# Slot numbers and scores of a routed-experts kernel: read from six small loads instead of copies on GpSimd, with two engines' loops written out

### What does this kernel compute?

```python
logits = x @ w_router.T
_, top_idx = jax.lax.top_k(logits, 1)
scores = sigmoid(logits) * one_hot(top_idx)
masked = scores.T[:, :, None] * x[None]            # per expert, its tokens times their score
gate, up = split(einsum('eth,ehf->etf', masked, gate_up_proj))
expert_out = einsum('etf,efh->eth', up * silu(gate), down_proj)
shared = (silu(x @ w_gate.T) * (x @ w_up.T)) @ w_down.T
out = x + attention(x) + shared + expert_out.sum(0)
```

### What does the change do?

Six transfers on SyncE's queue fetch row number and score of all 48 slot tiles, eight tiles each, into `slot_info`, which lies over the place of `same_expert` (and what follows it). They are issued among and behind the first four row loads. The scatters, ScalarE and VectorE read `slot_info` in place. GpSimd's copies and the waits for them are gone. The loops of ScalarE and VectorE over the pairs, which had ten pairs written out, then two rounds of six, then the last steps, are written out in full.

```diff
+        slot_info = nc.alloc_sbuf_tensor_at("slot_info", [P, NS, 2], F32, offset=top[0])
-        ids = sb("ids", [P, NS], U32)
-        slot_score = sb("slot_score", [P, NY, 2])
...
-            for p in range(10):
-                step(p, p % 2, (p - 2) // NY)
-                if between:
-                    between(p)
-            with eng.Fori(0, (NP - 12) // 6) as i:
-                for k in range(6):
-                    step(6 * i + 10 + k, k % 2, 6 // NY * i + (8 + k) // NY, (8 + k) % NY)
-            for p in range(NP - 2, NP + 2):
-                step(p, p % 2, (p - 2) // NY)
-                drain(p)
+            for p in range(NP + 2):
+                step(p, p % 2)
+                if between:
+                    between(p)
+                if p >= NP - 2:
+                    drain(p)
...
+            def load_info(n):
+                first = n * INFO * P
+                sp.dma_start(slot_info[:, n * INFO:(n + 1) * INFO, :],
+                             scratch[first:first + INFO * P, ID:ROW].rearrange("(t p) r -> p t r", p=P)
+                             ).then_inc(info_loaded[n], 16)
+
             for p in range(4):
                 if p >= 2:
                     sp.wait_ge(xet_done, p - 1)
-                    sp.wait_ge(ids_kept, p - 1)
-                    sp.wait_ge(scores_kept, p - 1)
                 load_rows(p * 2 * P, p % 2)
+                if p:
+                    load_info(p - 1)
+            for n in range(3, NS // INFO):
+                load_info(n)
             with sp.Fori(2, NP // 2) as i:
...
                     sp.wait_ge(xet_done, used[q])
-                    sp.wait_ge(ids_kept, used[q])
-                    sp.wait_ge(scores_kept, used[q])
                     load_rows(first_slot[q], q)
...
-            for p in range(AHEAD):
-                keep_ids(p)
-                keep_scores(p)
             for p in range(NP):
-                pool.wait_ge(ids_kept, p + 1)
+                if 2 * p % INFO == 0:
+                    pool.wait_ge(info_loaded[2 * p // INFO], 16)
                 pool.wait_ge(y_ready, p + 1)
                 for t in range(2 * p, 2 * p + used(p)):
                     if t % 2:
-                        if p + AHEAD < NP:
-                            keep_scores(p + AHEAD)
-                            keep_ids(p + AHEAD)
...
-                    pool.indirect_dma_start(y_rows, bass.IndirectOffsetOnAxis(ap=ids[:, t:t + 1], axis=0),
+                    pool.indirect_dma_start(y_rows, bass.IndirectOffsetOnAxis(ap=slot_info[:, t, 0:1].bitcast(U32), axis=0),
...
-                                                    scalar=slot_score[:, m, v:v + 1],
+                                                    scalar=slot_info[:, 2 * p + v, 1:2],
...
-                act.wait_ge(scores_kept, p + 1)
+                if 2 * p % INFO == 0:
+                    act.wait_ge(info_loaded[2 * p // INFO], 16)
                 for v in range(n):
                     last = act.activation(esg[q][:, v, :], big[q][:, v * GC:v * GC + FE], ACT.Silu,
-                                          scale=slot_score[:, m, v:v + 1])
+                                          scale=slot_info[:, 2 * p + v, 1:2])
...
-AHEAD = 5
+INFO = 8
```

More of the change, by code:

```diff
@@ L209, in build @@
         last_added = sem("last_added")
-        xe_loaded, ids_kept, scores_kept = sem("xe_loaded", 2), sem("ids_kept"), sem("scores_kept")
+        xe_loaded, info_loaded = sem("xe_loaded", 2), sem("info_loaded", NS // INFO)
         xet_done, xeh_ready, xel_ready = sem("xet_done"), sem("xeh_ready"), sem("xel_ready")
@@ L257, in phase_e, with phase_d, live @@
             second_half(B - 1, None)
-        def phase_d(eng, step, drain, between=None):
-            for p in range(10):
-                step(p, p % 2, (p - 2) // NY)
+        def phase_d(step, drain, between=None):
+            for p in range(NP + 2):
+                step(p, p % 2)
                 if between:
                     between(p)
-            with eng.Fori(0, (NP - 12) // 6) as i:
-                for k in range(6):
-                    step(6 * i + 10 + k, k % 2, 6 // NY * i + (8 + k) // NY, (8 + k) % NY)
-            for p in range(NP - 2, NP + 2):
-                step(p, p % 2, (p - 2) // NY)
-                drain(p)
-        def live(p, loop):
-            return loop or 0 <= p < NP
+                if p >= NP - 2:
+                    drain(p)
+        def live(p):
+            return 0 <= p < NP
         SENT = [sum(used_tiles for used_tiles in ([2] * (NP - 1) + [1])[r::NY]) for r in range(NY)]
@@ L465, in _ @@
                 weights_lo(t)
[L467 to L478, removed]
             def last_keys_hi(first, stop):
@@ L889, in _, with keep_hidden @@
             phase_c(first_half, second_half)
-            def keep_hidden(p, q, loop):
+            def keep_hidden(p, q):
                 dve.wait_ge(eht_done, p + 1)
-                dve.wait_ge(ey_done, p - 1 if loop else max(p - 1, 0))
+                dve.wait_ge(ey_done, max(p - 1, 0))
                 n = used(p)
@@ L897, in keep_hidden, with expert_hidden @@
                                 mid[1][:, 0:n * FC * P]).then_inc(eht_ready, 1)
-            def expert_hidden(p, q, m):
+            def expert_hidden(p, q):
                 dve.wait_ge(esg_ready, p + 1)
@@ L907, in expert_hidden, with step @@
                 last.then_inc(eh_ready, 1)
[L909 to L914, removed]
-                    return
[L916 to L920, removed]
+            def step(p, q):
+                if p == NP - 1:
+                    expert_hidden(p, q)
+                    keep_hidden(p - 1, 1 - q)
+                    return
+                if live(p - 1):
+                    keep_hidden(p - 1, 1 - q)
+                if live(p):
+                    expert_hidden(p, q)
+                if live(p + 2):
                     rows_lo(p + 2, q)
@@ L938, in _ @@
             rows_lo(1, 1)
-            phase_d(dve, step, drain, between)
+            phase_d(step, drain, between)
             phase_e(first_half, second_half)
@@ L1120, in _, with expert_gate, keep_rows @@
             load_table(ACT.Silu)
-            def expert_gate(p, q, m, loop):
+            def expert_gate(p, q):
                 n = used(p)
                 act.wait_ge(egu_done, 2 * p + n)
-                act.wait_ge(eh_ready, max(p - 1, 0) if not loop else p - 1)
-                act.wait_ge(scores_kept, p + 1)
+                act.wait_ge(eh_ready, max(p - 1, 0))
+                if 2 * p % INFO == 0:
+                    act.wait_ge(info_loaded[2 * p // INFO], 16)
                 for v in range(n):
                     last = act.activation(esg[q][:, v, :], big[q][:, v * GC:v * GC + FE], ACT.Silu,
-                                          scale=slot_score[:, m, v:v + 1])
+                                          scale=slot_info[:, 2 * p + v, 1:2])
                 last.then_inc(esg_ready, 1)
-            def keep_rows(p, q, sent, r=None):
-                loop = r is not None
+            def keep_rows(p):
                 act.wait_ge(ey_done, p + 1)
-                r = r if loop else p % NY
-                if loop or sent:
+                r, sent = p % NY, p // NY
+                if sent:
                     act.wait_ge(y_sent[r], 32 * sent)
@@ L1140, in keep_rows, with step @@
                 act.copy(flat(y[r][:, 0:n, :]), acc[0][:, 0:n * P]).then_inc(y_ready, 1)
[L1142 to L1146, removed]
+            def step(p, q):
+                if p == NP - 1:
+                    expert_gate(p, q)
                     load_table(ACT.Exp)
-                    keep_rows(p - 2, q, sent)
+                    keep_rows(p - 2)
                     return
-                if not loop and p == NP:
+                if p == NP:
                     exp(B - 1, 0)
                     exp(B - 1, 1)
[L1153 to L1157, removed]
+                if live(p - 2):
+                    keep_rows(p - 2)
+                if live(p):
+                    expert_gate(p, q)
+                if live(p + 2):
                     rows_hi(p + 2, q)
@@ L1165, in drain @@
                     exp(B - 1, 3)
-            phase_d(act, step, drain, between)
+            phase_d(step, drain, between)
             phase_e(first_half, second_half)
@@ L1426, in _, with gate_up @@
             phase_c(first_half, second_half)
-            def gate_up(p, q, v, e, loop):
+            def gate_up(p, q, v, e):
                 if v == 0:
                     pe.wait_ge(xel_ready, p + 1)
-                    pe.wait_ge(eh_ready, p - 1 if loop else max(p - 1, 0))
+                    pe.wait_ge(eh_ready, max(p - 1, 0))
                 w = [flat(m[:, bass.ds(e[v], 1), :]) for m in (weh, wel)]
@@ L1460, in step @@
                 e, e_before = ahead.pop()
-                if live(p, False):
+                if live(p):
                     for v in range(used(p)):
-                        gate_up(p, q, v, e, False)
```

(7 more changed lines are left out.)

### What does the profiler show before the change?

One profiled execution on the slowest core, in us unless ns is written; L12 is line 12 of the kernel. 1 busy time (PEld: TensorE's weight loads), 2 busy tenths in 40 slices (PEclk: granted clock), 3 DMA queues, 4 the chain that ended last, 5 costly groups with the idle time before them and its releaser, 6 DMA issues.

```text
span 222.3 us, 4940 instructions
## 1 busy us (share of the span) xinstructions
PE 207.7 (93%) x1405; PEld 180.4 (81%) x1405; DVE 149.8 (67%) x358; ACT 128.7 (58%) x305; POOL 146.9 (66%) x278
## 2 busy tenths in 40 slices
PE   4999999999999999999997999999999989967993
PEld 4787888887777898899895878999997969845893
DVE  2986969879767578868783648766664666425733
ACT  2475977876566756867756356444444436536641
POOL 3465785930388888888831378898989898872200
PEclk9999999999999999999999999999999999999999
DMA  5999999994063118215423222223232321004963
GB/s 156 291 383 306 222 265 175 156 238 201 13 173 103 36 39 200 74 44 141 127 56 79 51 67 73 80 60 90 78 92 63 86 75 41 3 0 156 312 195 97
DMA packets 26951, 28.30 MB, mean 127 GB/s; under 512 B 2579, under 2 KB 23066, under 8 KB 26288
## 3 DMA queue, kind: packets, MB, share of 16 engines
q1 hardware_dynamic: 24400, 23.77, 42.5%
q0 software_dynamic: 2528, 4.24, 6.1%
HBM read 14.28 MB, written 10.50 MB: 111 GB/s over the span
## 4 chain that ended last, share of the span: by engine, by line
PE 66%; issue 11%; POOL 11%; DVE 3%; DMA 3%; ACT 3%; another core or an unknown queue 1%; POOLq 0%; SPq 0%; ACTq 0%; DVEq 0%
PE acc L1368 13%; PE mid L1349 7%; PE acc L1235 6%; PE big L1175 5%; POOL y_rows L515 5%; PE big L1177 4%; PE big L1176 4%; PE acc L1454 4%; PE big L1336 4%; PE big L1333 4%; DMA xe<-scratch 3%; PE big L1368 2%; PE mid L1185 2%; PE mid L1205 2%; PE acc L1196 2%
## 5 line engine op out<-in xcount | busy, mean ns | idle before, releaser
L515 POOL DMA_INDIRECT y_rows<-y,ids x47 | 46.9, 998 | 11.9 <-issue 8.3
L463 POOL DMA_INDIRECT scratch<-rows,slot x32 | 34.2, 1067 | 17.8 <-DVE slot L744 12.7
L1368 PE MATMUL acc<-vr_all,pt 128*128 128x128 f32 x246 | 35.7, 280 | 4.0 <-issue 2.3
L1368 PEld LDWEIGHTS acc<-vr_all,pt 128*128 128x128 f32 x246 | 31.6, 191 | 6.2 <-issue 4.4
L794 DVE TENSOR_REDUCE negmax<-big 128x1 f32<-128x128 f32 (+7 forms) x32 | 23.9, 755 | 14.4 <-PE big L1336 9.5
L1067 ACT COPY pt<-mid 128x512 f32<-128x512 f32 (+3 forms) x48 | 22.8, 476 | 17.8 <-PE mid L1349 14.4
L896 DVE COPY eht<-mid 128x512 f32<-128x512 f32 (+1 forms) x24 | 16.3, 681 | 24.5 <-PE mid L1443 16.4
L1140 ACT COPY y<-acc 128x256 f32<-128x256 f32 (+1 forms) x24 | 8.8, 367 | 36.7 <-PE acc L1454 23.6
L1055 ACT ACTIVATE prob<-big,negmax 128x128 f32<-128x128 f32 (+7 forms) x32 | 23.8, 743 | 10.7 <-DVE negmax L794 7.8
L1454 PEld LDWEIGHTS acc<-wed,eht 128*128 128x128 f32 x188 | 24.3, 191 | 3.3 <-issue 1.7
L1454 PE MATMUL acc<-wed,eht 128*128 x188 | 25.4, 277 | 0.5 <-DVE eht L896 0.4
(11 more groups left out here) (142 smaller groups left out, 465.0 us busy)
## 6 DMA issues: line engine op xcount, KB each, us to landing
we_raw<-w_gate_up SPq DMA_DIRECT2D x4, 1024.0 KB, 10.5
scratch<-blank SPq DMA_DIRECT2D x1, 3120.0 KB, 30.3
xe<-scratch SPq DMA_DIRECT2D x24, 130.0 KB
q_raw<-qk_all SPq DMA_DIRECT2D x8, 256.0 KB
k_raw<-qk_all SPq DMA_DIRECT2D x8, 256.0 KB
wed<-w_down SPq DMA_DIRECT2D x1, 2048.0 KB, 34.4
expert_out<-y_rows SPq DMA_DIRECT2D x8, 256.0 KB, 4.8
out<-res SPq DMA_DIRECT2D x7, 256.0 KB, 3.3
```

Source lines behind the costliest of these rows:

```text
L463: pool.indirect_dma_start(scratch, bass.IndirectOffsetOnAxis(ap=slot[:, t:t + 1], axis=0), rows[:, t, :], None).then_inc(row_sent[t % FLY] ...
L515: pool.indirect_dma_start(y_rows, bass.IndirectOffsetOnAxis(ap=ids[:, t:t + 1], axis=0), y[p % NY][:, t % 2, :], None, bounds_check=NT * P ...
L1368: last = pe.matmul(weighed(b, g, r), pt[n % 2][:, cols], v, start=kb == 0 and (r == 0 or own_bank), stop=True, skip_group_check=True)
```

### What were the times without the change?

| | |
|---|---|
| median of 3 timed runs | 219.39 us |
| span of the profiled execution | 222.3 us |
| TensorE busy (matmul) | 207.7 us, 93% |
| GpSimd busy | 146.9 us, 66% |
| VectorE, ScalarE busy | 149.8 us, 128.7 us |
| scatter of `y`, GpSimd | 47, mean 998 ns |
| share of the chain that ended last: PE, issue, POOL | 66%, 11%, 11% |

### What was predicted before the run?

GpSimd was taken to set the pace through most of the experts' loop. 219.4 us - 3.2 (copies removed) + 2 (stall from small loads) = 218.2 us, 215.6 to 221.5 in 8 of 10.

### Did it help?

Faster: a run takes 1.4% less time than it did.

| | before | after |
|---|---|---|
| median | 219.29 us (218.82 to 219.52, 4 runs) | 216.08 us (215.98 to 216.35, 4 runs) |
| ratio after to before | | 0.9863, 95% interval 0.9847 to 0.9878 |
| span of the profiled execution | 222.3 us; again: 217.2 us | 214.2 us |

The change is worth 3.2 us by the times; the prediction was 218.2 us, 1.1 us of gain. The first profile of before is not a good measure of it: its span is 3 us above the timed median, while in the timed runs whose spans were recorded (217.0 to 219.2 us for before) the time is some 2 us above the span. A second profile of the unchanged kernel has 217.2 us, so the difference to explain is 3.0 us of span, not 8.1.

A forecast was written before the change was run, and what follows sets the result against it.

The forecast's parts named there:

- what the removal is worth: Experts' loop: without the two copies GpSimd's pair falls 0.24 us to about 2.96; at most 2.7 us, 3.2 at TensorE's own pace.
- 19 pairs of TensorE at 3.10 us: Pairs 4 to 23 of TensorE's row transposes take 58.88 us, 3.10 each, against its own pace of 2.93.
- GpSimd sets the pace through most of the loop: Experts' loop: GpSimd takes 3.20 us per pair of tiles, TensorE's own pace is 2.93, and GpSimd's lag reaches TensorE.
- ScalarE's copy of y wait for a free buffer: Experts' loop: ScalarE's copy of y waits for a free buffer, one of two ways GpSimd's lag reaches TensorE; no separate size.
- the stall of 2 us from the small loads: Before pair 4's rows: last four small loads take some 5 us of queue against 3 us of slack; about 2 us, once.
- The way to slower: At the full 34 ns per packet, pair 4's rows come about 7 us late and TensorE stands still: 223 us.
- written-out loops change little: ScalarE's and VectorE's loops over the pairs: writing them out should change little, as both have idle time in each step.

### Why the prediction had the right sign and a third of the size

- **Main cause of the 3.2 us.** GpSimd was a little slower than TensorE over the experts' loop (3.20 against 2.93 us per pair of tiles), and the two small copies per pair, 0.24 us, were most of the difference. Removing them brought GpSimd to 2.96 us and its last key split 4.5 us earlier (189.05 for 193.53 us). From the fifth pair of tiles to the scores that read GpSimd's last keys TensorE then took 65.34 us, 67.96 before. Idle copies put back without any other change made that stretch 67.91 us again and took the kernel from 216.1 to 219.8 us (in the profile 1.0 us of it arose before the loop and is not theirs); the kernel before with other work, the key splits, moved off GpSimd's loop had 65.48 us there and took 216.18 us in all. So it is GpSimd's total time in the loop that counted, not the copies' place in it.
- **Right: what the removal is worth.** The prediction put 3.2 us on the faster GpSimd, from 0.24 us per pair (exactly what was measured) and TensorE reaching its own 2.93 us (it did). The measured gain with GpSimd's copies replaced by the six loads, and nothing else, was 3.1 us.
- **Right by a wrong path.** It read the 3.2 us as 19 pairs of TensorE at 3.10 us, from a profile of before with a span of 222.3 us beside a time of 219.3. In a second profile, of 217.2 us, the same 19 pairs take 56.69 us, 2.98 each, and only 0.96 us of the gain lies there. Another 1.5 us was TensorE's wait for GpSimd's last key split, behind the loop, which the prediction did not name; the view shows it only as "issue". The last 0.5 us of the 3.0 lie in the final stores and were not taken apart. The division is not fixed: in a profile of the kernel with only its loops written out TensorE lost 1.9 us over the pairs and stood 0.35 before the keys, with the same length over both. That the 3.2 us came out is in part luck.
- **Wrong: that GpSimd sets the pace through most of the loop.** TensorE kept its own 2.93 us per pair for the first 13 of the 19 pairs in that profile; GpSimd fell behind unseen and held TensorE only late. Nor did ScalarE's copy of y wait for a free buffer there, as was said: all its waits ended with TensorE.
- **Wrong, and what made the miss: the stall of 2 us from the small loads.** It took 1.3 us of all DMA engines per load, a figure set below the 2.2 us that 34 ns a packet gives and taken from no row, and 5 us for the four loads ahead of the rows of the fifth pair. The trace has 9.2 ns per packet of 8 bytes, 0.59 us per load, 2.4 us for four, and SyncE issued the load of those rows 1.5 us later than before. That is under the slack: the rows were wanted at 125.76 us and TensorE had no wait. The stall was 0. 219.4 - 3.2 + 0 is 216.2, and 216.1 was measured. A packet was priced by its count alone from packets 65 times as large. The way to slower has a slip besides: four loads at 2.2 us against 3 us of slack are 5.8 us late, not 7, and give 222 us.
- **The margin is small, though.** With every small load issued twice, the rows of the fifth pair were issued 4.3 us later than in the changed kernel and TensorE stood 3.2 us, so the slack there was about 1.1 us. Its granted clock was 0.5 for some 3.5 us behind that, and the kernel took 221.4 us. The forecast of how the time could end slower, rows that come too late, was a real one at twice the loads.
- **Right: written-out loops change little.** With ScalarE's and VectorE's loops written out and nothing else changed the time was 0.9996 of before (0.997 to 1.0022).

### What carries over to other kernels?

When a helper engine runs slightly slower than the engine that bounds a loop, its lag adds up and arrives wherever the two meet first: here at the row loads, the last key split, or the read-back. Taking away one meeting point moves the wait to another: with GpSimd's key splits ending two pairs earlier TensorE no longer waited for keys, but the stretch that holds both waits stayed at 67.9 us, and the kernel took 218.7 us in place of 219.3. Taking enough work off the helper removes all (216.1 to 216.2 us), and past that point more relief buys at most a few tenths. Compare the profile's span with the timed runs before multiplying its gaps by a count, price tiny DMA packets from packets of their own size where there are any, measure over a stretch that holds every meeting point, and look for idle time of the helper ahead of the loop: moving its free work there was worth as much as this whole change.

### What did the runs show of the hardware?

- By an estimate from one window an 8-byte packet from DRAM cost 9.2 ns of a DMA engine, and one of 520 bytes 33 ns; 1,024 of the small ones landed in 2.9 us by the median beside other traffic, a row load of 256 large ones in 2.4 us.
- After TensorE stood 3.2 us for one late load, it ran at half of the clock (0.50) for about 3.5 us; the pair behind the wait took 4.83 us in place of 2.93. A late load cost 5.1 us of span where the wait itself was 3.2. The one execution of ten without the lower clock was 1.3 to 2.9 us faster than the rest. A wait of 2.2 us behind the loop, in the run with two idle copies, was not followed by a lower clock in its profile: the record has full clock from 12.0 us on to 216.8 us. Five of its twelve executions had a mean of 0.990 to 0.992, though, and their stretches were not recorded.
